# Experts' first norm: row statistics of seven sequences and three weight loads placed in the state-space stage

## What was changed

Statistics of sequences 0 to 6 are computed in the last turn of the state-space stage: three after the state carries, two before the mean square of the gated rows, two after the second norm's apply. One GpSimd instruction makes the roots of all seven (28 values per partition) at that stage's end. The experts stage applies norms 0 and 1 at its start, computes the statistics of sequence 7 alone, and applies the rest in order. The three weight loads are issued at the start of the state-space stage. The tiles lie outside both stages, with one slot per sequence.

```diff
--- before.py
+++ after.py
@@ -1511,7 +1511,34 @@
                 (self.neg_a[:, :], a["a_log"].broadcast_to([P, NH])))
-def state_space_block(kit, a, ssm):
+class ExpertInputs:
+
+
+    def __init__(self, sb):
+        self.wr = sb("wr", [P, 2, E8])
+        self.s13 = sb("e_s13", [P, 3, INNER])
+        self.s2 = sb("e_s2", [P, IT, C])
+        self.stats = sb("e_stats", [P, J, 6])
+        self.mv = sb("e_mv", [P, B, J, 2])
+        self.var_eps = sb("e_var_eps", [P, B, J])
+        self.rstd = sb("e_rstd", [P, B, J])
+
+    def loads(self, a):
+        return (self.wr[:, :, :], a["wr"]), (self.s13[:, :, :], a["s13"]), (self.s2[:, :, :], a["s2"])
+
+    def row_sums(self, kit, dve, s):
+
+        dve.drain()
+        return ln_stats(dve, kit.h[:, s * J:(s + 1) * J, :], self.stats, self.mv[:, s], self.var_eps[:, s], 1e-5)
+
+    def row_roots(self, kit, pool, first, end):
+        n = (end - first) * J
+        return pool.tensor_tensor(self.rstd[:, first:end, :].rearrange("p s j -> p (s j)"),
+                                  self.var_eps[:, first:end, :].rearrange("p s j -> p (s j)"),
+                                  kit.minus_half[:, 0:1].broadcast_to([P, n]), ALU.pow)
+
+
+def state_space_block(kit, a, ssm, late):
     nc = kit.nc
     with kit.phase() as ctx:
@@ -1584,6 +1611,7 @@
         order = ssm_order()
         place = {key: n for n, key in enumerate(order)}
         LOADS = 5
+        late_in, late_sums, late_roots = kit.sems("d_late_in d_late_sums d_late_roots")
         block = ctx.enter_context(nc.Block())
         def bank(key):
@@ -1600,6 +1628,8 @@
             for dst, src in ((d_skip[:, :], a["d_skip"]), (norm_w[:, :], a["norm_w"]), (w_out[:, :, :], a["w_out"]),
                              (wf1[:, :, :], a["wf1"]), (wf2[:, :, :], a["wf2"])):
                 sp.dma_start(dst, src).then_inc(loaded, 16)
+            for dst, src in late.loads(a):
+                sp.dma_start(dst, src).then_inc(late_in, 16)
             for t in range(B):
                 sp.wait_ge(conv_done, 4 * t + 1)
                 if t > 0:
@@ -1607,6 +1637,7 @@
                     sp.wait_ge(spread_ready, (J - 1) * t)
                 sp.dma_start(c_twice[0:DS, :], conv[DS:P, t % 2, 3, :]).then_inc(c_moved, 16)
                 sp.dma_start(c_twice[DS:P, :], conv[DS:P, t % 2, 3, :]).then_inc(c_moved, 16)
+            sp.wait_ge(late_in, 48)
         @block.gpsimd
         def _(pool):
@@ -1646,6 +1677,9 @@
             make()
             for t in range(-1, B):
                 turn(t)
+            pool.wait_ge(late_sums, B - 1)
+            late.row_roots(kit, pool, 0, B - 1).then_inc(late_roots, 1)
+            pool.wait_ge(late_roots, 1)
         @block.vector
         def _(dve):
@@ -1810,12 +1844,19 @@
                                   bank(key).rearrange("p (r n) -> p r n", r=2)[:, :, 0:C], ALU.add)\
                     .then_inc(by_dve["o"], 1)
+            def late_rows(t, seqs):
+
+                if t == B - 1:
+                    for s in seqs:
+                        late.row_sums(kit, dve, s).then_inc(late_sums, 1)
+
             def turn(t):
                 ends, begins, later = t >= 0, t + 1 < B, t + 2 < B
                 u = t + 1
                 if ends:
                     for j in range(J - 1):
                         carry(t, j)
+                    late_rows(t, range(0, 3))
                 if begins:
                     step_1(u)
                     conv_tile(u, 0)
@@ -1830,6 +1871,7 @@
                     split_sums(u)
                     conv_tile(u, 3)
                 if ends:
+                    late_rows(t, range(3, 5))
                     mean_square(t)
                 if ends:
                     add_out(t, 0)
@@ -1837,6 +1879,7 @@
                     norm_2(t)
                 if ends:
                     apply_2(t)
+                    late_rows(t, range(5, B - 1))
                 if begins:
                     for j in range(J):
                         times_dt(u, j)
@@ -2283,7 +2326,7 @@
         eng.wait_ge(sem, n)
-def experts_tower(kit, a, dealt, out, out_rows):
+def experts_tower(kit, a, dealt, out, out_rows, late):
     nc = kit.nc
     with kit.phase() as ctx:
@@ -2291,13 +2334,7 @@
         V = [P, NB, E8]
         x1 = sb("e_x1", [P, NB, CX])
         xT = sb("e_xT", [P, B, 2, T])
-        wr = sb("wr", [P, 2, E8])
-        s13 = sb("e_s13", [P, 3, INNER])
-        s2 = sb("e_s2", [P, IT, C])
-        stats = sb("e_stats", [P, 2, J, 6])
-        mv = sb("e_mv", [P, 2, J, 2])
-        var_eps = sb("e_var_eps", [P, 2, J])
-        rstd = sb("e_rstd", [P, 2, J])
+        wr, s13, s2, mv, rstd = late.wr, late.s13, late.s2, late.mv, late.rstd
         gate = sb("e_gate", [P, 2, T])
         f = sb("e_f", [P, FR, T])
         tag = sb("r_tag", [P, NB], I32)
@@ -2358,8 +2395,8 @@
         ps_ue = [bank.rearrange("p (k n) -> p k n", k=2) for bank in (ps_u[:, 0, :], ps_u[:, 1, :], ps_o[:, 1, :])]
         ps_oe = ps_o[:, 0, :].rearrange("p (r n) -> p r n", r=CB)
-        wr_in, s_in, var_ready, rstd_ready, xn_ready, dup_ready, xT_psum, xT_ready, logit_psum = kit.sems(
-            "e_wr_in e_s_in e_var_ready e_rstd_ready e_xn_ready e_dup_ready e_xT_psum e_xT_ready e_logit_psum")
+        var_ready, rstd_ready, xn_ready, dup_ready, xT_psum, xT_ready, logit_psum = kit.sems(
+            "e_var_ready e_rstd_ready e_xn_ready e_dup_ready e_xT_psum e_xT_ready e_logit_psum")
         g_psum, g_ready, u_psum, f_ready, o_psum, h_done, out_set = kit.sems(
             "e_g_psum e_g_ready e_u_psum e_f_ready e_o_psum e_h_done e_out_set")
         made, made_f, same_psum, same_ready, before_ready, shifted, exp_ready = kit.sems(
@@ -2381,9 +2418,6 @@
                 for dst, src in ((w13e, a["w13e"]), (w2e, a["w2e"])):
                     sp.dma_start(dst[:, e % 2], src[e]).then_inc(w_in[e % 2], 16)
-            sp.dma_start(wr[:, :, :], a["wr"]).then_inc(wr_in, 16)
-            for dst, src in ((s13[:, :, :], a["s13"]), (s2[:, :, :], a["s2"])):
-                sp.dma_start(dst, src).then_inc(s_in, 16)
             for e in range(2):
                 load_expert(e)
             sp.wait_ge(scattered, 2 * NB * 16)
@@ -2409,40 +2443,27 @@
         @block.gpsimd
         def _(pool):
-            def root(s):
-                pool.wait_ge(var_ready, s + 1)
-                past(pool, xn_ready, s - 1)
-                ln_rstd(kit, pool, rstd[:, s % 2, :], var_eps[:, s % 2, :]).then_inc(rstd_ready, 1)
-
-            root(0)
             pool.memset(hotT[:, :], 0.0).then_inc(made, 1)
             for e in range(E8):
                 pool.memset(order[:, e:e + 1], float(E8 - e))
-            root(1)
+            pool.wait_ge(var_ready, 1)
+            late.row_roots(kit, pool, B - 1, B).then_inc(rstd_ready, 1)
             pool.wait_ge(made, 1)
             pool.affine_select(out=hotT[:, :].rearrange("e (b f) -> e b f", f=E8),
                                in_=hotT[:, :].rearrange("e (b f) -> e b f", f=E8), compare_op=ALU.not_equal,
                                fill=1.0, base=0, pattern=[[0, LO], [-1, E8]], channel_multiplier=1)
             pool.memset(ones[:, :], 1.0)
             pool.iota(first_i[:, :], pattern=[[0, 1]], base=-1, channel_multiplier=CAP).then_inc(made, 1)
-            root(2)
             for q in range(QUARTS):
                 for n in range(3):
                     last = pool.memset(three[:, q, n:n + 1], (n + 1) << (TOP_BIT - 1 - 2 * q))
-                if q == 7:
-                    root(3)
             last.then_inc(made, 1)
-            root(4)
             pool.iota(tag[:, :], pattern=[[-P, NB]], base=N, channel_multiplier=-1).then_inc(made, 1)
-            root(5)
             pool.wait_ge(made, 4)
             pool.tensor_copy(x1[:, :, 1], tag[:, :]).then_inc(made, 1)
-            root(6)
             pool.wait_ge(same_ready, 1)
             pool.affine_select(out=before[:, :], in_=same[:, :], compare_op=ALU.is_gt, fill=0.0, base=0,
                                pattern=[[1, P]], channel_multiplier=-1).then_inc(before_ready, 1)
-            root(7)
-
             pool.wait_ge(made, 5)
             pool.wait_ge(dup_ready, B)
             pool.wait_ge(slot_ready, 1)
@@ -2490,15 +2511,11 @@
         @block.vector
         def _(dve):
-            def norm_stats(s):
-                dve.drain()
-                ln_stats(dve, kit.h[:, s * J:(s + 1) * J, :], stats[:, s % 2], mv[:, s % 2], var_eps[:, s % 2], 1e-5)\
-                    .then_inc(var_ready, 1)
-
             def norm_apply(s):
-                dve.wait_ge(rstd_ready, s + 1)
-                ln_apply(dve, x1[:, s * J:(s + 1) * J, TAGS:CD], kit.h[:, s * J:(s + 1) * J, :], mv[:, s % 2],
-                         rstd[:, s % 2]).then_inc(xn_ready, 1)
+                if s == B - 1:
+                    dve.wait_ge(rstd_ready, 1)
+                ln_apply(dve, x1[:, s * J:(s + 1) * J, TAGS:CD], kit.h[:, s * J:(s + 1) * J, :], mv[:, s],
+                         rstd[:, s]).then_inc(xn_ready, 1)
```

(16 more changed lines are left out.)

## What the kernel has to compute

```python
def _layernorm(x, axis=-1, eps=1e-05):
    m = jnp.mean(x, axis=axis, keepdims=True)
    v = jnp.var(x, axis=axis, keepdims=True)
    return (x - m) / jnp.sqrt(v + eps)
...
    h = _L0_tok_ref(x, L0_tok_W)
    h = h + _L0_attn_ref(_layernorm(h, axis=-1), ...)
    h = h + _L0_ffn_ref(_layernorm(h, axis=-1), ...)
    h = h + _L1_attn_ref(_layernorm(h, axis=-1), ...)
    h = h + _L1_ffn_ref(_layernorm(h, axis=-1), L1_ffn_Wr, L1_ffn_w1, L1_ffn_w3, L1_ffn_w2, L1_ffn_s1, L1_ffn_s3, L1_ffn_s2)
    return h
...
def _L1_ffn_ref(x, Wr, w1, w3, w2, s1, s3, s2):
        ...
        logits = flat @ Wr
        probs = jax.nn.softmax(logits, axis=-1)
        topk_p, topk_i = jax.lax.top_k(probs, TOP_K)
        ...
        shared = jax.nn.silu(flat @ s1) * (flat @ s3) @ s2
        out = routed + shared
        return out.reshape(b, s, h)
```

## Where the time went without the edit

| what | value |
|---|---|
| time, median of 3 runs | 2103.85 us (2097.66 to 2105.65) |
| profiled execution, its own time | 2098.48 us |
| span of its trace | 2095.7 us |
| TensorE matmul busy | 1893.6 us (90%) |
| VectorE busy | 1140.6 us (54%) |
| ScalarE busy | 738.5 us (35%) |
| GpSimd busy | 426.4 us (20%) |
| last state-space residual / first statistics of the experts stage | 1325.66 / 1329.67 us into the span |
| first shared-expert matmul | 1342.27 us into the span |
| mean granted TensorE clock | 0.946 of full speed |

### Profiler output for the unedited kernel

The page is one execution under the profiler, slowest core; times in us unless marked ns, Lnnn a source line. Parts: engine busy times, 40 slices in busy tenths (PEclk is TensorE's granted clock), DMA queues, the critical chain, the costliest instruction groups (busy, mean ns, idle before and its releaser), DMA issues. The chain is left out here.

```text
span 2095.7 us, 28064 instructions
## 1 busy us (share of the span) xinstructions
PE 1893.6 (90%) x10067; PEld 1210.1 (58%) x10075; DVE 1140.6 (54%) x2777; ACT 738.5 (35%) x1248; POOL 426.4 (20%) x567
## 2 busy tenths in 40 slices
PE   4986458999999999879999997799999999999996
PEld 2343432444544444446666665455558888888886
DVE  5898668667666765357888885357222222222221
ACT  1434013554455545445555553131111111211111
POOL 5300210022022101111111111100551223222232
PEclk9988568999999999979999998799999999999998
DMA  3600022111112111000000000200113322222321
GB/s 64 197 31 0 1 64 62 45 54 54 54 39 61 54 54 31 1 32 6 6 11 6 6 6 1 102 1 1 59 53 91 70 58 54 42 63 63 70 38 20
DMA packets 79627, 90.33 MB, mean 43 GB/s; under 512 B 26291, under 2 KB 69493, under 8 KB 78241
## 3 DMA queue, kind: packets, MB, share of 16 engines
q1 hardware_dynamic: 63362, 74.57, 11.5%
q0 software_dynamic: 16128, 13.97, 4.2%
HBM read 54.96 MB, written 34.75 MB: 43 GB/s over the span
## 5 line engine op out<-in xcount | busy, mean ns | idle before, releaser
L1028 DVE TENSOR_REDUCE row_max<-c_ps_m 128x1 f32<-128x512 f32 x384 | 253.2, 687 | 112.1 <-PE c_ps_m L1198 106.7
L1376 ACT ACTIVATE e<-c_ps_s 128x512 f32<-128x512 f32 x384 | 216.4, 596 | 221.1 <-PE c_ps_s L1214 220.4
L2483 POOL DMA_INDIRECT out<-m_o,m_row_of x80 | 125.7, 1571 | 276.2 <-issue 249.6
L2682 DVE TENSOR_TENSOR e_f<-e_ps_u,e_gate 128x512 f32<-128x512 f32 x80 | 55.3, 692 | 205.6 <-PE e_ps_u L2873 205.6
L2883 PE MATMUL e_ps_o<-m_w,e_f 128*128 128x192 f32 x960 | 162.7, 326 | 0.9 <-DVE m_o L2690 0.9
L2943 ACT ACTIVATE e_gate<-e_ps_g 128x512 f32<-128x512 f32 x80 | 47.8, 597 | 325.3 <-PE e_ps_g L2873 325.3
L1198 PE MATMUL c_ps_m<-c_kT,qT 96*128 96x512 bf16 x384 | 150.2, 398 | 10.4 <-DVE row_max L1028 9.5
L1214 PE MATMUL c_ps_s<-qT,c_kT 97*128 97x512 bf16 x384 | 144.6, 386 | 13.0 <-ACT e L1376 5.6
L2883 PEld LDWEIGHTS e_ps_o<-m_w,e_f 128*128 128x128 f32 x960 | 155.1, 190 | 1.2 <-issue 1.2
L2690 DVE TENSOR_SCALAR m_o<-e_ps_o,m_w_of 128x192 f32<-128x192 f32 x80 | 29.7, 413 | 143.5 <-PE e_ps_o L2883 143.5
L1225 PE MATMUL c_ps_a<-e,v 128*32 128x512 f32 x768 | 105.4, 621 | 1.0 <-ACT e L1376 1.0
(11 more groups left out here) (469 smaller groups left out, 4068.1 us busy)
## 6 DMA issues: line engine op xcount, KB each, us to landing
spread<-parts SPq DMA_DIRECT2D x24, 384.0 KB, 2.3
qT<-spread SPq DMA_DIRECT2D x144, 64.0 KB, 2.5
c_kT<-spread SPq DMA_DIRECT2D x144, 64.0 KB, 2.5
m_w<-in_w13e SPq DMA_DIRECT2D x8, 1152.0 KB, 5.1
dealt<-x SPq DMA_DIRECT2D x8, 970.0 KB, 10.6
m_x<-dealt SPq DMA_DIRECT2D x40, 194.0 KB, 2.4
m_w<-in_w2e SPq DMA_DIRECT2D x8, 576.0 KB, 6.2
out<-h SPq DMA_DIRECT2D x8, 384.0 KB, 4.7
```

Source lines behind the costliest of these rows:

```text
L1028: dve.tensor_reduce(row_max[:, n // J, n % J:n % J + 1], ps_m[:, n % 2, :], AX_X, ALU.max)\
L1376: act.activation(e[:, n % LIVE_E, :], ps_s[:, n % 2, :], ACT.Exp, scale=QSCALE).then_inc(e_ready, 1)
L2483: pool.indirect_dma_start(out=out_rows, out_offset=bass.IndirectOffsetOnAxis(ap=row_of[:, n % 2, r:r + 1], axis=0), in_=o[:, n % 2, r, :], ...
```

## A guess before measuring

The prediction took TensorE's chain of waits to bound the kernel from about 1382 us on, with waits for normed rows ahead of it. Gains of 3.7 and 6.2 us less 0.7 gave 9.2 us, so 2094.7 us, range 2088 to 2100.

## On the chip

Run time stayed within half a per cent, down by 0.40%.

| what | kernel before | changed kernel |
|---|---|---|
| time, median of 7 runs each | 2101.13 us (2097.66 to 2109.03) | 2093.61 us (2088.44 to 2098.60) |
| ratio, 95% interval | | 0.9960 (0.9942 to 0.9979) |
| profiled execution, its own time | 2098.48 us | 2093.50 us |
| span of its trace | 2095.7 us | 2091.8 us |

The medians are 7.5 us apart; the interval of the ratio is 4.4 to 12.2 us of 2101. The two traces are only 3.9 us apart, so they have to be cut into stretches before they say anything.

A forecast was written before the change was run, and what follows sets the result against it.

The forecast's parts named there:

- Head: Start of the experts stage, 1329.67 to 1333.36 us: the stage begins with the apply, without two sequences' statistics and one root; 3.7 us gained.
- Five steps: Second half of shared-expert tile 0 to that of tile 5, 34.9 us: without statistics TensorE's own work sets the step; 6.2 us gained.
- best case: Tile 0 to tile 5 of the shared expert: each step falls from 7.0 to about 5.5 us, 7.3 us gained at best.
- The clock's part: Part of the shared-expert steps: clock granted at 0.83 on average, TensorE's work doesn't shrink at 1.2 GHz; 6.2 us taken, not 7.3.
- Price: Last state-space turn: statistics of about 5.6 us go into 5.16 us idle, 3.7 into 3.53; slip 0.5 to 0.8, taken 0.7 us.
- Loads: Earlier weight loads: nothing expected, as the router's first matmul waited for ScalarE's copy, not for a weight.
- Everything saved ahead of the end reaches the end: From about 1382 us on the chain of waits stays on TensorE, so what is gained ahead should reach the end.
- The strongest way to the other side: Shared-expert steps at half clock: 55 us in place of 34.9, kernel about 2121 us; slower by over 0.5% had chance 0.05.

## Afterwards

### Why the prediction held, and where its steps were off

The forecast was 2094.7 us (2088 to 2100), a gain of 9.2 us on 2103.85, most likely within 0.5%. The median came out at 2093.61 us, ratio 0.9960, with an interval of 0.9942 to 0.9979. The time is met more closely than the gain: beside the changed kernel the kernel before had a median of 2101.13 us, so the medians are 7.5 us apart, with an interval of 4.4 to 12.2. **The main cause of the gain is that the row statistics no longer stand on VectorE ahead of the apply that TensorE waits for: at the experts stage's start this is worth 3.7 us, between the steps of the shared expert 6.5 us.** With the statistics of sequences 0 and 1 alone moved, the head fell from 16.6 to 13.1 us and the kernel took 2100.18 us; with those of 2 to 6 alone moved, the five steps fell from 34.9 to 28.4 us and it took 2096.84 us; both beside 2104.03 us for the kernel before, measured with them.

- **Head, forecast 3.7 us.** Measured 3.73 us. Two sequences' statistics stood between the stage's first VectorE instruction and the first apply, and all behind it kept its length (12.94 us before, 12.90 after). The forecast named a root as well; it cost nothing there, as GpSimd made it beside the second sequence's statistics (1331.60 to 1332.61 us).
- **Five steps, forecast 6.2 us with 7.3 as the best case.** Measured 6.47 us. The reasoning was that without statistics the wait for normed rows becomes shorter than TensorE's own work, about 5.5 us a step; the steps took 5.54 us, with TensorE busy for 28.44 of 28.44 us. The best case missed one thing: one step holds two matmuls of the routing and takes 6.27 us. They had been hidden in TensorE's idle time: in that step it waited for only 0.22 us before, in the other four for 0.77 to 1.20. Of the 6.47 us 4.06 are these waits, about 1.6 are clock, and about 0.8 are the first matmul after each wait, which held TensorE about 0.17 us longer than one without a wait.
- **The clock's part.** The forecast took 1.1 us off for a clock granted at 0.83 in part of the stretch, as if half clock would stay. It did not: with VectorE out of the way the five steps ran at 1.00 throughout, and about 1.6 us of the 6.47 are matmuls that had run at 1.2 GHz (TensorE was busy for 1.91 us less in the first two steps, about 0.34 of it slower starts). That deduction and the missed matmuls nearly cancelled (7.3 - 0.7 for the longer step is 6.6), so the term's size was right for partly wrong reasons. The Trainium skill, page "TensorE: Matmul & The Clock Gate", section "HAM oscillation — how this bites in real kernels", describes a matmul loop that waits in every iteration and so falls back to the low clock again and again. The trace before agrees with that only in part: TensorE waited in all five steps (0.94, 0.77, 0.22, 1.20 and 0.94 us), but the clock fell once, around the first wait (granted 0.60 and 0.55 from 1352 to 1356 us), and was at 1.00 through the other four. The trace after, with no waits, shows 1.00.
- **Price, forecast 0.7 us.** The gating product of the last state-space turn comes 0.97 us later after the turn's first carry (8.47 for 7.50 us), as three statistics took 6.0 us with the gaps between instructions and found 5.16 us of idle time; the mean square of the gated rows comes 1.21 us later (16.60 for 15.39). Both are more than the forecast 0.5 to 0.8 us. The slip of the mean square stayed off the path, as VectorE waited for TensorE behind it in both traces (1.81 us before, 1.19 after), but only just: GpSimd's root of that mean square ended 0.1 us before the wait did, and with the statistics of 2 to 6 alone moved it was the root that VectorE waited for. At the stage's last residual only 0.33 us of it was left: two stretches of matmuls behind it took 4.33 for 4.75 and 3.41 for 3.64 us, with the clock changing at other points of them. Another 0.13 us was lost between the stages. Together 0.46 us, of which 0.1 to 0.2 may be scatter: with the loads alone moved, and no statistics in that turn, the same two stretches took 0.11 and 0.07 us more than before.
- **Loads, forecast nothing.** With the loads alone moved the kernel took 2102.46 us, ratio 0.9997 (0.9986 to 1.0008); with them put back and the statistics moved it took 2096.04 us, ratio 0.9959, as the whole change. No matmul had waited for them before, and with them put back none waited for them in the shorter head either.
- **Everything saved ahead of the end reaches the end, as forecast.** From tile 5 to the end the two traces differ by 0.04 us in 714.5; that it is so little is in part luck, as over all six traces this stretch took 714.3 to 715.1 us.
- **The strongest way to the other side, half clock in the steps (2121 us), didn't happen.** The busier engine kept the full clock.

The change's own stretches sum up to 9.7 us, while the medians beside it are 7.5 us apart and the two profiled spans 3.9. The medians' interval, 4.4 to 12.2 us, holds the 9.7. For the spans the rest is scatter from ahead of the changed code: the profiled execution of the kernel before took 2098.48 us, where the median of 29 later runs is 2104.03, and the changed kernel's trace is 5.80 us longer ahead of the last turn of the state-space stage, 3.34 of them in a stretch of the first turn that takes 10.4 or 13.7 us by the clock alone. Against that median the changed kernel's 2093.61 us would be 10.4 us less, though it was measured at another time. Of the remaining 2.46 us ahead of turn 0, 1.67 arise 43 us into the span, in matmuls that neither kernel changed: twelve took 2.23 us for 1.53 and the next four 2.90 for 1.88, with the clock granted at 0.54 and 0.60 from 44 to 48 us, where the kernel before had 1.00. Where the other 0.8 us arise stays open.

### What to carry to other kernels

Where an engine with spare time prepares rows for TensorE, look at the order of its work between TensorE's last signal and the next thing that TensorE waits for: work there that depends on neither can go into an idle stretch of an earlier stage, if the buffers last that long. Here the gain per step was TensorE's idle time, which was less than the work removed (0.22 to 1.20 us of about 1.85), plus about 0.17 us for the slower start behind each wait and what the clock gave back. Compare traces stretch by stretch between the same instructions: here 9.7 us of effect showed as 3.9 us of span. Over six traces the 335 us from turn 0's first scan output to the last turn's first carry agreed within 0.1 us, and the 714 us behind tile 5 within 0.8 us.

### What the runs showed of the hardware

- After the same idle time of TensorE (7.27 or 7.28 us) and with the same work behind it, the clock came back early or late: the stretch took 10.37 us in two traces and 13.71 to 13.82 us in four, a difference of 3.4 us in a single turn. By the granted clock in windows of 1 us it came back about 6.7 us after the stretch's first matmul in the two and 13.5 to 13.7 us after it in the four. The two are the kernel before and one with both early statistics and early loads; among the four, one has no early loads and one no early statistics. The Trainium skill, page "TensorE: Matmul & The Clock Gate", section "What's actually happening", says that the hardware's activity window runs freely and doesn't start with the kernel, and puts the run-to-run shift of the transition at about 500 ns. That the moment shifts from run to run agrees with these traces; no run here shows the window itself. The shift measured here is about 7 us, larger than the page's, and the measurement decides.
- The dip in the steps is reproducible, unlike that one: the five steps took 34.91, 34.93 and 34.93 us in the three traces that have statistics between them, and 28.44, 28.43 and 28.43 us in the three that have none.
- The first transpose matmul after a wait held TensorE for 0.33 us at full clock, where the same matmul without a wait ahead of it held it for 0.16 us: 0.50 us over three steps with the clock at 1.00 in both kernels.
- One GpSimd power over 28 columns took 4.78 us; over 20, 8 and 4 columns it took 3.52, 1.73 and 1.01 to 1.11 us in these traces. The one over 28 ended at 1321.66 us, off the path, 10 us before the stage's last residual began; seven separate ones at 1.01 us would have been 7.1 us, an estimate.
